# A five-layer graph network on one core: edge buckets in four passes, node stages between edge units

### What is the reference?

```python
for l in range(5):
    h = leaky(x @ W1[l] + b1[l]) @ W2[l] + b2[l]                 # node stage
    e = leaky(edge_attr @ We1[l] + be1[l]) @ We2[l] + be2[l]     # edge stage
    msg = h[src] * e * dot_scale[l]
    agg = segment_sum(msg, dst)
    out = x + agg * res_w[l]
    x = layernorm(out) * ln_g[l] + ln_b[l]                       # node stage
```

### What does the change do?

The tiles are ordered in four passes: targets 0 to 7 by sources 0 to 7, targets 8 to 24 by sources 0 to 7, targets 0 to 7 by sources 8 to 24, targets 8 to 24 by sources 8 to 24. Each block's sum is therefore taken twice in a layer. The 25 blocks form four node groups; the node stages of the next layer are cut into small operations per group, and each is put into a given step of the edge loop, on all four engines. The loop over units runs through all five layers without a break. The edge product has one PSUM bank instead of two, the other bank serves the node groups, and the wait ahead of the edge product is for the sum of the unit just before. The ops for gain and bias of the layer norm (L1963, L1964) move to GpSimd. The slot of an edge is worked out by eleven VectorE operations in place of one, once.

```diff
 UNITS = -(-NB // QUAD)
 ZEROED = 5
-BUCKETS = NB + 1
+SPLIT = 8
+NODE_GROUPS = ((0, 8), (8, 14), (14, 20), (20, 25))
+NODE_AT = (47, 66, 76, 86)
 SLOTTED = 656
 SLOT_ROWS = P * SLOTTED
 ROW = ED + 2
@@ -48,7 +50,25 @@
 FILLS = 8
 BATCH = 8
 NO_CARRY = BATCH * KEYS
+ALL_STEPS = LAYERS * STEPS
 assert TILES % (QUAD * SLOTS) == 0
+
+
+def bucket_order():
+
+    tiles, passes = [], []
+    near, far = range(SPLIT), range(SPLIT, NB)
+    for targets, sources in ((near, near), (far, near), (near, far), (far, far)):
+        for c in targets:
+            for b in sources:
+                tiles += [(len(passes), c, b)] * (2 if b == c else 1)
+            passes.append((c, len(tiles) - 1))
+    pad = [tiles[-1]] * (SLOTTED - len(tiles))
+    passes[-1] = (passes[-1][0], SLOTTED - 1)
+    return tiles + pad, passes
+
+
+BUCKETS_IN_ORDER, PASSES = bucket_order()
 
 
...
@@ -429,11 +477,14 @@
                      (dst_i[:, :], dst_t)]
         ALL_IN = 16 * (len(weights) + len(nodes))
 
-        def bucket(t):
-
-            c = min(t // BUCKETS, NB - 1)
-            i = t - c * BUCKETS
-            return c, min(i if i <= c else i - 1, NB - 1)
+        def group_of(m):
+
+            b0, b1 = NODE_GROUPS[m % 4]
+            return m // 4 + 1, slice(b0, b1), b1 - b0
+
+        def groups_at(step):
+
+            return [(m, step - (m // 4 * STEPS + NODE_AT[m % 4])) for m in range(4 * LAYERS)]
 
...
                     sp.wait_ge(scatter_done, used)
                     sp.dma_start(pair_of(hot_dst, at), hot_targets_in[of]).then_inc(dst_in[at], 16)
-                store_out()
+                for g, (b0, b1) in enumerate(NODE_GROUPS):
+                    sp.wait_ge(rows_added, g + 1)
+                    full = min(b1, NB - 1)
+                    sp.dma_start(out[b0 * P:full * P, :].rearrange("(b p) d -> p b d", p=P),
+                                 X[:, b0:full, :]).then_inc(written, 16)
+                sp.dma_start(out[(NB - 1) * P:NODES, :], X[0:LAST_BLOCK, NB - 1, :]).then_inc(written, 16)
+                sp.wait_ge(written, 16 * (len(NODE_GROUPS) + 1))
...
+                def weigh_rows(m):
+                    k, b, n = group_of(m)
+                    pool.wait_ge(rows_scaled, m + 1)
+                    nc.gpsimd.tensor_tensor(X1[:, b, :], normed[:, b, :], bc(LG[:, k - 1, :], 1, n), ALU.mult)\
+                      .then_inc(rows_weighed, 1)
+
...
+                    nc.gpsimd.tensor_tensor(X[:, b, :], X[:, b, :], X1[:, b, :], ALU.add).then_inc(rows_added, 1)
+
+                for s in range(-6, ALL_STEPS + 10):
+                    if s % 2 == 0 and s // 2 + 3 < PAIRED:
+                        cast_sources(s // 2 + 3)
+                    if 0 <= s < ALL_STEPS:
+                        rest(s)
+                        low_part(s)
+                    for m, t in groups_at(s):
+                        if m == 4 * LAYERS - 1:
+                            continue
+                        if t == 7:
+                            weigh_rows(m)
+                        if t == 8:
+                            keep_rows(m)
+                        if t == 9 and m >= 4 * (LAYERS - 1):
+                            add_rows(m)
 
             branch(pool, program)
...
+                def square_rows(m):
+                    _, b, _ = group_of(m)
+                    act.wait_ge(rows_centred, m + 1)
+                    nc.scalar.activation(own[:, b, :], neighbours[:, b, :], ACT.Square).then_inc(rows_squared, 1)
...
+                def bias_group(m, u):
+                    k, _, n = group_of(m)
+                    wide_of = (n + 1 - u) // 2 * P
+                    act.wait_ge(group_hidden, 2 * m + u + 1)
+                    nc.scalar.activation(hid_z[:, u, 0:wide_of], node_ps[:, 0:wide_of], ACT.Identity,
+                                         bias=B1[:, k:k + 1]).then_inc(group_biased, 1)
+
+                def high_group(m):
+                    k, b, _ = group_of(m)
+                    act.wait_ge(group_summed, m + 1)
+                    last = max(t for t in range(SLOTTED) if b.start <= BUCKETS_IN_ORDER[t][2] < b.stop)
+                    act.wait_ge(gather_done, (k - 1) * STEPS + last // UNIT + 1)
+                    nc.scalar.activation(Hp[:, b, 0, :], own[:, b, :], ACT.Copy).then_inc(group_high, 1)
+
...
+                    if s % 2 == 0 and s // 2 + 2 < PAIRED:
                         keep_attr(s // 2 + 2)
-                    if 0 <= s + 2 < STEPS:
+                    if 0 <= s + 2 < ALL_STEPS:
                         bias_edges(s + 2)
-                    if 0 <= s - 1 < STEPS:
+                    if 0 <= s - 1 < ALL_STEPS:
                         mid_part(s - 1)
-                    if 0 <= s < STEPS:
+                    if 0 <= s < ALL_STEPS:
                         high_part(s)
+                    for m, t in groups_at(s):
+                        if t == 2:
+                            square_rows(m)
+                        if t == 4:
+                            root_rows(m)
+                        if m >= 4 * (LAYERS - 1):
+                            continue
+                        if t == 8:
+                            copy_group(m)
+                        if t in (10, 12):
+                            bias_group(m, (t - 10) // 2)
+                        if t == 17:
+                            high_group(m)
+                        if t == 19:
+                            mid_group(m)
...
+                def edge_rows(n):
+                    l = n // STEPS
                     pe.wait_ge(act_done, n + 1)
-                    wait(pe, e_added, n - 1)
+                    wait(pe, e_added, n)
                     for j in range(QUAD):
-                        last = nc.tensor.matmul(e_ps[:, n % 2, j * P:(j + 1) * P], act_u[:, n % 2, j * P:(j + 1) * P],
+                        last = nc.tensor.matmul(edge_ps[:, j * P:(j + 1) * P], act_u[:, n % 2, j * P:(j + 1) * P],
                                                 WE2[:, l, :, :], start=True, stop=True)
                     last.then_inc(e_done, 1)
 
...
-                        if c == 0 and b % 8 == 0:
-                            pe.wait_ge(h_ready, 4 * l + b // 8 + 1)
+                        a, c, b = BUCKETS_IN_ORDER[u * UNIT + k]
+                        if c == 0 and l == 0 and b % 8 == 0:
+                            pe.wait_ge(h_ready, b // 8 + 1)
+                        for g, (b0, _) in enumerate(NODE_GROUPS):
+                            if c == 0 and l > 0 and b == b0:
+                                pe.wait_ge(group_ready, 4 * (l - 1) + g + 1)
                         for r in range(3):
                             last = nc.tensor.matmul(g_ps[:, n % 2, k, :], hot_src[:, q % RING * 2 + u % 2, k, :],
                                                     Hp[:, b, r, :], start=r == 0, stop=r == 2)
                     last.then_inc(gather_done, 1)
 
...
-                        c, _ = bucket(t)
-                        first = t % BUCKETS == 0 and t < NB * BUCKETS
-                        at = l * NB + c
-                        ends = t + 1 == SLOTTED or bucket(t + 1)[0] != c
+                        a, _, _ = BUCKETS_IN_ORDER[t]
+                        first = t == 0 or BUCKETS_IN_ORDER[t - 1][0] != a
+                        ends = t == PASSES[a][1]
+                        at = l * len(PASSES) + a
                         if first:
                             wait(pe, block_taken, at - 1)
...
+                def turn_group(m):
+                    _, b, n = group_of(m)
+                    pe.wait_ge(rows_scaled, m + 1)
+                    wait(pe, group_summed, m)
+                    for i in range(0, n, 2):
+                        width = min(2, n - i) * D
+                        last = nc.tensor.transpose(node_ps[0:width, i // 2 * P:(i // 2 + 1) * P],
+                                                   rows_buf[:, (b.start + i) * D:(b.start + i) * D + width], ident[:, :])
+                    last.then_inc(group_turned, 1)
...
+                def rows_of_group(m):
+                    k, _, n = group_of(m)
+                    pe.wait_ge(group_leaky, 2 * m + 2)
+                    for i in range(n):
+                        last = nc.tensor.matmul(node_ps[:, i * D:(i + 1) * D], hid[:, i % 2, i // 2 * P:(i // 2 + 1) * P],
+                                                W2[:, k, :], start=True, stop=True)
+                    last.then_inc(group_projected, 1)
...
+                    elif late_one and STEPS <= s + 3 < ALL_STEPS:
                         hidden_edges(s + 3)
                         hidden_edges(s + 4)
-                    if 0 <= s - 2 < STEPS:
+                    if 0 <= s - 2 < ALL_STEPS:
                         scatter_rows(s - 2)
+                    for m, t in groups_at(s):
+                        if m >= 4 * (LAYERS - 1):
+                            continue
+                        if t == 7:
+                            turn_group(m)
+                        if t in (10, 12):
```

(156 more changed lines are left out.)

157 lines of the change are left out of this document (102 added, 55 removed).

### What does the profiler show before the change?

The page is one execution under the profiler, slowest core; times in us unless marked ns, Lnnn a source line. Parts: engine busy times, 40 slices in busy tenths (PEclk is TensorE's granted clock), DMA queues, the critical chain, the costliest instruction groups (busy, mean ns, idle before and its releaser), DMA issues.

```text
span 2599.9 us, 62392 instructions
## 1 busy us (share of the span) xinstructions
PE 2065.3 (79%) x23497; PEld 1666.0 (64%) x23498; DVE 1835.4 (71%) x2922; ACT 1117.4 (43%) x1936; POOL 1434.9 (55%) x1403
## 2 busy tenths in 40 slices
PE   2566658985788477777776899969997899969995
PEld 0233347985788356566654788848886788848884
DVE  8666668766432678888887777757776777767776
ACT  3666641011101233333333566646664566646663
POOL 1777775005775045554553477727774477727774
PEclk9999998987898689999998999979998899989997
DMA  6111111000110123232222243414442243414441
GB/s 226 21 25 24 21 25 24 1 0 13 27 26 13 40 79 96 87 96 88 93 90 86 80 130 130 136 38 135 135 130 95 83 135 128 133 48 131 131 132 55
DMA packets 229815, 207.04 MB, mean 80 GB/s; under 512 B 135891, under 2 KB 144339, under 8 KB 228539
## 3 DMA queue, kind: packets, MB, share of 16 engines
q1 hardware_dynamic: 216251, 196.33, 25.3%
q0 software_dynamic: 13312, 7.27, 1.3%
HBM read 151.39 MB, written 52.13 MB: 78 GB/s over the span
## 4 chain that ended last, share of the span: by engine, by line
PE 59%; DVE 20%; ACT 10%; issue 7%; ACTq 2%; POOL 2%; DVEq 0%; DMA 0%; SPq 0%; POOLq 0%
PE e_ps L1220 14%; PE agg_ps L1017 12%; PE agg_ps L1236 10%; PE agg_ps L1255 10%; PE z_ps L1212 8%; ACT adj L914 7%; DVE adj L1844 2%; DVE adj L1834 2%; DVE adj L1816 2%; DVE adj L1823 2%; PE e_ps L1127 1%; PE z_ps L1275 1%; DVE outs L1627 1%; ACT adj L868 1%; POOL adj L699 1%
## 5 line engine op out<-in xcount | busy, mean ns | idle before, releaser
L699 POOL TENSOR_TENSOR adj<-adj 128x512 f32<-128x512 f32 x410 | 449.4, 1096 | 393.2 <-ACT adj L854 378.6
L704 POOL TENSOR_TENSOR adj<-adj 128x512 bf16<-128x512 f32 x410 | 446.4, 1089 | 303.5 <-ACT adj L860 303.5
L670 POOL DMA_INDIRECT slots<-staged,slot_at x416 | 452.3, 1087 | 184.7 <-issue 130.5
L1220 PE MATMUL e_ps<-adj 128*128 128x128 f32 x3280 | 465.5, 286 | 24.8 <-DVE adj L1823 24.7
L854 ACT ACTIVATE adj<-adj 128x512 bf16<-128x512 f32 x410 | 258.3, 630 | 471.2 <-DVE adj L1816 471.2
L1807 DVE TENSOR_TENSOR adj<-e_ps,adj 128x512 f32<-128x512 f32 x410 | 283.5, 692 | 244.8 <-PE e_ps L1220 242.9
L1220 PEld LDWEIGHTS e_ps<-adj 128*128 128x128 f32 x3280 | 406.5, 195 | 68.8 <-DVE adj L1823 68.8
L1255 PEld LDWEIGHTS agg_ps<-adj 128*128 128x128 fp8e4 x3280 | 276.3, 101 | 203.2 <-issue 188.7
L1823 DVE SCALAR_TENSOR_TENSOR adj<-adj 128x512 f32<-128x512 f32 x410 | 368.8, 900 | 36.3 <-ACT adj L847 36.1
L1017 PE MATMUL agg_ps<-parts,adj 128*128 128x194 bf16 (+1 forms) x3750 | 338.9, 253 | 67.0 <-ACT parts L945 67.0
L1255 PE MATMUL agg_ps<-adj 128*128 128x192 bf16 x3280 | 362.5, 254 | 26.8 <-POOL adj L704 26.8
(11 more groups left out here) (236 smaller groups left out, 1842.9 us busy)
## 6 DMA issues: line engine op xcount, KB each, us to landing
adj<-turned_attr SPq DMA_DIRECT2D x164, 256.0 KB, 3.0
adj<-hot_sources SPq DMA_DIRECT2D x164, 256.0 KB, 3.5
adj<-hot_targets_in SPq DMA_DIRECT2D x164, 256.0 KB, 2.7
slots<-cat SPq DMA_DIRECT2D x8, 1394.0 KB, 17.8
adj<-slots SPq DMA_DIRECT2D x41, 272.0 KB, 3.2
turned_attr<-adj SPq DMA_DIRECT2D x41, 256.0 KB, 3.4
hot_sources<-adj SPq DMA_DIRECT2D x41, 256.0 KB, 2.0
hot_targets_in<-adj SPq DMA_DIRECT2D x41, 256.0 KB, 2.0
```

The source lines that it names most:

```text
L670: nc.gpsimd.indirect_dma_start(out=slots, out_offset=bass.IndirectOffsetOnAxis(ap=slot_at[:, t:t + 1], axis=0), in_=staged[:, k % 2, j, :] ...
L699: nc.gpsimd.tensor_tensor(rest_u[:, u % 2, :, :], msg_u[:, u % 2, :, :], parts_u[:, u % 3, :, 0, :], ALU.subtract).then_inc(rest_done, 1)
L704: nc.gpsimd.tensor_tensor(parts_u[:, u % 3, :, 2, :], rest_u[:, u % 2, :, :], parts_u[:, u % 3, :, 1, :], ALU.subtract).then_inc(low_done, 1)
L1220: last = nc.tensor.matmul(e_ps[:, n % 2, j * P:(j + 1) * P], act_u[:, n % 2, j * P:(j + 1) * P], WE2[:, l, :, :], start=True, stop=True)
```

### What were the times without the change?

| what | value |
|---|---|
| time, median of 3 runs | 2601.95 us (2601.78 to 2603.2) |
| profiled execution | 2601.66 us, span 2599.9 us |
| busy share of the span: PE, DVE, ACT, POOL | 79%, 71%, 43%, 55% |
| chain that ended last: PE, DVE, ACT, issue | 59%, 20%, 10%, 7% |
| one boundary's node stages between 1760 and 2050 us, PE busy (L1127, L1137, L1116) | 8.1 + 0.5, 6.2, 2.8 + 0.3 us |
| the same, DVE busy, without L1963 and L1964 | 20.3 us |
| the same, ACT busy | 14.5 us |
| mean of one L1807, L1823, L1816 in that stretch (DVE) | 692, 894, 682 ns |
| mean of one L699, L704 in that stretch (POOL) | 1098, 1088 ns |
| mean of one L860, L854, L847 in that stretch (ACT) | 630, 630, 671 ns |
| last block sum to the end of the span | 2575.68 to 2599.9 us |

### What did the forecast say?

TensorE bounds the steady stretch, VectorE layer 0. Four layers save 80 us, layer 0 adds 25, slots 5, the end gives back 10: 60 us less, 2540 us, 8 times in 10 between 2475 and 2600 us.

### What happened to the run time?

The edit saved 2.5% of the run time.

The kernel after takes 2537.35 us (median of 4 runs, 2536.87 to 2538.56), the kernel before 2602.57 us beside it; the ratio is 0.9748, 95% interval 0.9731 to 0.9765. The prediction was 2540 us.

The account below looks back on a forecast made before the run.

Parts of the forecast that it names:

- The four boundaries between layers leave the path, 170 us: Between layers: four boundaries, each 42.6 us of node work and refilling, 170 us in all, leave the path.
- Layers 1 to 4 last 271 us each: Edge loop of layers 1 to 4: a layer lasts about 271 us instead of 291.1, 80 us less for four.
- TensorE's node matmuls cost 14 us and pushes by the other engines' operations 8 us more: Steady stretch of a layer: TensorE gains about 14 us of node work; pushes by single operations add 8 us net.
- 25 more block sums push the units: VectorE's loop per layer: 25 more block sums at 0.68 us, 17 us of work, counted within the 8 us of pushes.
- One PSUM bank instead of two for the edge product costs little: Edge product: the single bank should cost little, as gather and scatter cover the edge sum; no size given.
- Layer 0 grows by 25 us, as VectorE bounds it: Layer 0: VectorE, busy 16.56 of 20 us, sets the pace, so added work lengthens the layer by about 25 us.
- Working out the new slots costs 5 us, the end gives back 10 us: Outside the layers: slots cost 5 us more; the end, with five blocks to finish, gives back about 10 us.
- The slower case: VectorE loop: every sum and node operation delays fully, units 3.5 us, layers 288 us, near 2625 us; slower 0.10.

### Why was the prediction nearly right?

The main cause of the outcome: the node stages left the four boundaries between layers. The time from a layer's last message product to the next layer's first, summed over the four boundaries, fell from 193.8 to 23.0 us, 170.8 us less; 114 us of it came back as longer layers. The prediction of 2540 us had this shape, and the kernel took 2537.35 us. Point by point:

- *The four boundaries between layers leave the path, 170 us.* Measured 170.8 us less. The two are not quite the same quantity. The 170 us were what four layers took over 82 full units each, with nothing left afterwards. The gap between products also holds what a layer's last units gained by running out early (2.09 and 1.41 us instead of about 3.0 us a step), and of the 23.0 us that are left, 11 us lie above four ordinary steps. So the close agreement is in part luck. The refilling can go too: with the node stages of layers 1 to 4 left out, layers join at an ordinary unit step, 2.98 us.
- *Layers 1 to 4 last 271 us each, where their units alone took 248.5 us.* Measured 274.9 us from one layer's first product to the next layer's, 26.4 us over the units. From first to last product the growth was 27.4 to 27.5 us in layers 1 to 3, and 20.3 us in layer 4, where only the closing layer norm begins and the last units run out early as before. Taken so, the term was mis-sized by 12.6 us over four layers: 102.6 us instead of 4 times 22.5.
- *Of this, TensorE's node matmuls cost 14 us and pushes by the other engines' operations 8 us more.* With the node stages of layers 1 to 4 left out, 21.6 us a layer vanish (274.9 against 253.3 us). The other 4.8 us (253.3 us against 82 units of 3.03 us) are close to what the four passes and 50 block sums cost alone, 4.7 us. That is 26.4 us where 22 us were put down. The split does not hold either: cutting the node matmuls to the least gave back only 7.7 us a layer, cutting VectorE's node operations 2.3 us, those of ScalarE and GpSimd 1.5 us, all at once 16.0 us. The prediction added up engines that run side by side; where one is relieved, another is nearly as late.
- *25 more block sums push the units.* With the four passes and 50 sums put into the kernel before, and nothing else, a layer grew by 4.7 us. The prediction's 8 us was for these sums and the pushes of the node operations together, which was too little.
- *One PSUM bank instead of two for the edge product costs little.* With this alone the kernel took 2603.38 us beside 2602.19 us, ratio 1.0004 (0.9994 to 1.0013): nothing that shows.
- *Layer 0 grows by 25 us, as VectorE bounds it.* This step failed: it grew by 11.4 us. With the passes and sums alone it grew by 3.4 us; with the unbroken loop and the single bank as well, but without node operations, by 7.3 us. The prediction took VectorE as full there, and it was busy 408 of 476.5 us. With the change it was busy 438 of 487.9 us, so 18 of the 30 us more came out of its idle time, and in most of the layer a unit went from 5.97 us only to between 6.02 and 6.04 us.
- *Working out the new slots costs 5 us, the end gives back 10 us.* Measured 5.4 us more ahead of layer 0, and 11.9 us less from the last product to the end.

Two terms missed in opposite ways, layer 0 by 13.6 us too much and layers 1 to 4 by 12.6 us too little, and so the sum came out within 3 us. That closeness is luck. The slower case that the prediction named, 3.5 us in every unit, came true only at the ends of a layer: 24 units at 3.49 us, 24 at 3.07 us and 32 at 3.43 us, in layer 2.

What the prediction did not see is that VectorE's node operations become longer between edge units: at 512 columns 691 ns became 1168 ns (leaky), 688 ns became 1205 ns (low part), while the one with a PSUM operand took 674 ns, before 687. They wait for a GpSimd operation that is already running: in layers 1 to 4, 20 node operations of 512 columns with two SBUF operands began during one, and each ended 546 to 553 ns after it; six in layer 0 began with none running and took 674 to 679 ns. The Trainium skill, page "SBUF — State Buffer", section "SBUF: two separate sides", says that VectorE operations with two SBUF inputs and GpSimd operations that read SBUF share a port pair, which whoever starts first holds for its whole instruction. The trace agrees: with VectorE's node operations cut to 2 of 64 features, one of 12 elements a row that started 0.47 us into a GpSimd operation took 0.65 us and ended 0.03 us after it. That these waits cost time is not shown. With the node operations of all engines small, reductions in place of these operations (157 ns instead of 524 and 460) left a layer at 258.9 us; at full size it was not tried.

The kernel before already had this wait, in the leaky of its edges: 894 ns, beside 692 and 682 ns for the two other operations of a unit. There the change made it rarer. In layers 1 to 4, 316 of 328 of these operations began while a GpSimd operation ran, and 119 of 328 do in the kernel after; the mean fell to 784 ns, which is 9 us less for the 82 units of a layer. So VectorE got back part of the work that the prediction added to it. With the passes and sums alone it was 124 of 328 and 760 ns, so the fall came with them.

### What carries over to other kernels?

Where a serial stage is moved into a loop in which several engines are each half to fully busy, count the serial time as won (here 170.8 us) and then price what comes back from the loop itself, per unit and per stretch; here 114 us came back, two thirds. Do not add up the engines' new busy times: cut each engine's part alone and all together. Here the single cuts gave back 11.5 us a layer in sum and all together 16.0 us, and the difference says how far the engines stand in for each other. An engine that is busy 86% of the time and is taken to set the pace can still have room: in layer 0 VectorE took on 30 us of busy time while the layer grew by 11.4 us.

### What did the runs show of the hardware that was not expected?

A VectorE operation's recorded length holds its wait for GpSimd. In layers 1 to 4 of the kernel after, 119 records of the edge leaky (L2022) begin while a GpSimd operation runs; they last 962 ns on average and end 547 to 657 ns after it; the 209 others last 682 ns. Operations of a unit with one operand in PSUM (L2008, 689 and 690 ns) and the reductions of the block sums (L2050, 349 and 347 ns) show no such difference. So a long mean in a list of groups can be a wait, and a smaller shape does not take it away.

TensorE's granted clock stays at the upper of its two levels, 1.00, from 1440 us to 2500 us of the kernel after. At the boundaries of before its mean fell as low as 0.62, where TensorE was busy 11.84 of 20 us and waited for the node stages in between (window, length, busy us of PE, PEld, DVE, ACT and POOL with counts, clock, DMA share, GB/s):

```profile
1700.00:1720.00 20.00, 11.84 (x42) 7.71 (x42) 11.24 (x20) 6.37 (x12) 0.15 (x1) 0.62 0.04 13
```
